# The 512-wide aggregation: one round of 17 gathered tiles per block becomes 15 tiles and a loop of single tiles

## The edit

The first 15 tiles of each of the 46 blocks (1,920 edges) are now loaded, gathered and multiplied without an inner loop, with their counts worked out from the step. What is left, from `min(first + 1920, next block's first)` to the next block's first, goes 128 edges at a time through an inner loop on each engine, with one buffer each for record, one-hot and rows; the overflow edges of the four table blocks use that loop too (128 at a time, no longer 32). The first tile of a block opens the PSUM sum, and the matmul with zeros that did so is gone. VectorE works out the starts of the rests once, at the beginning of the layer. The quarters are 4, 4, 4 and 3 tiles.

```diff
+WT = 15
+RW = WT * P
...
-                QUARTERS = [(0, 4), (4, 8), (8, 12), (12, T)]
+                QUARTERS = [(0, 4), (4, 8), (8, 12), (12, WT)]
...
                     return (i - (PAIRS - TABLED)) % 2 if isinstance(i, int) and i >= PAIRS - TABLED else s
+
+                def round_of(s, i):
+
+                    if isinstance(i, int) and i >= PAIRS - TABLED:
+                        return (PAIRS - TABLED) + (i - (PAIRS - TABLED)) // 2
+                    return i
+
+                def filled_of(s, i):
+
+                    if isinstance(i, int) and i >= PAIRS - TABLED:
+                        return 2 * (PAIRS - TABLED) + (i - (PAIRS - TABLED))
+                    return 2 * i + s
...
-                        ends = [first_edge[0:1, bass.ds(b + e, 1)] for e in range(2)]
+                        ends = [rest_from[0:1, bass.ds(b, 1)], first_edge[0:1, bass.ds(b + 1, 1)]]
...
+                def load_records(engine, s, i):
+                    if tabled(s, i):
+                        return
+                    t, r = record_of(s, i), round_of(s, i)
+                    lo = engine.value_load(first_edge[0:1, bass.ds(block_at(s, i), 1)], min_val=0, max_val=E)
+                    engine.wait_ge(round_gathered[t], r + 1)
+                    engine.dma_start(record[t][:, 0:WT, :].rearrange("p j c -> p (j c)"),
+                                     edges[bass.ds(lo, RW), :].rearrange("(p j) c -> p (j c)", j=WT)).then_inc(record_loaded[t], 16)
+
+                def load_own(engine, s, i):
+                    engine.wait_ge(own_used[s], i + 1)
+                    engine.dma_start(own[s][:, :], block_rows(table, block_at(s, i))).then_inc(own_loaded[s], 16)
...
+                    sp.wait_ge(rest_ready, 1)
+
+                    def load_rest(s, i):
+                        lo, hi = rest_range(sp, s, i)
+                        with sp.Fori(lo, hi, P) as at:
                             sp.wait_ge(few_used, few_of(sp, few) + 1)
-                            sp.dma_start(few_record[:, :], edges[bass.ds(at, OV), :]).then_inc(few_loaded, 16)
+                            sp.dma_start(few_record[:, :], edges[bass.ds(at, P), :]).then_inc(few_loaded, 16)
                             sp.reg_add(few, few, 1)
 
                     def load_block(s, i):
-                        lo, hi = edge_range(sp, s, i)
-                        if tabled(s, i):
-                            load_few(lo, hi)
-                        else:
-                            t = record_of(s, i)
-                            with sp.Fori(lo, hi, RE) as at:
-
-                                sp.wait_ge(round_gathered[t], count_of(sp, rounds[t]) + 1)
-                                sp.dma_start(record[t][:, :, :].rearrange("p j c -> p (j c)"),
-                                             edges[bass.ds(at, RE), :].rearrange("(p j) c -> p (j c)", j=T)).then_inc(record_loaded[t], 16)
-                                sp.reg_add(rounds[t], rounds[t], 1)
-                        sp.wait_ge(own_used[s], i + 1)
-                        sp.dma_start(own[s][:, :], block_rows(table, block_at(s, i))).then_inc(own_loaded[s], 16)
+                        load_records(sp, s, i)
+                        load_rest(s, i)
+                        load_own(sp, s, i)
...
-                    def gather_few(lo, hi):
-                        with pool.Fori(lo, hi, OV) as at:
+                    def gather_rest():
+                        lo, hi = [pool.snap(reg, min_val=0, max_val=E) for reg in bounds]
+                        with pool.Fori(lo, hi, P) as at:
                             before = few_of(pool, few)
                             wait_apart(pool, few_loaded, before * 16 + 16, 16)
                             pool.indirect_dma_start(
@@ -2249,35 +2261,32 @@
                             pool.reg_add(few, few, 1)
 
                     def gather(s, i):
-                        lo, hi = [pool.snap(reg, min_val=0, max_val=E) for reg in bounds]
                         if tabled(s, i):
-                            gather_few(lo, hi)
+                            gather_rest()
                             keep(load_next(s, i))
                             return
                         t = record_of(s, i)
-                        with pool.Fori(lo, hi, RE) as at:
-                            wait_apart(pool, record_loaded[t], count_of(pool, rounds[t]) * 16 + 16, 16)
-                            before = count_of(pool, filled)
-                            for q, (j0, j1) in enumerate(QUARTERS):
-
-                                wait_apart(pool, quarters_used, before * NQ + q + 1, 1)
-                                for j in range(j0, j1):
-                                    pool.indirect_dma_start(
-                                        out=gathered[:, j * w:(j + 1) * w], out_offset=None, in_=table,
-                                        in_offset=bass.IndirectOffsetOnAxis(ap=record[t][:, j, 0:1], axis=0),
-                                    ).then_inc(rows_gathered[q], 16)
-                                    if j == QUARTERS[2][1]:
-                                        found = load_next(s, i)
-                            pool.reg_add(rounds[t], rounds[t], 1)
-                            pool.reg_add(filled, filled, 1)
+                        found = None
+                        wait_apart(pool, record_loaded[t], round_of(s, i) * 16 + 16, 16)
+                        for q, (j0, j1) in enumerate(QUARTERS):
+
+                            wait_apart(pool, quarters_used, filled_of(s, i) * NQ + q + 1, 1)
+                            for j in range(j0, j1):
+                                pool.indirect_dma_start(
+                                    out=gathered[:, j * w:(j + 1) * w], out_offset=None, in_=table,
+                                    in_offset=bass.IndirectOffsetOnAxis(ap=record[t][:, j, 0:1], axis=0),
+                                ).then_inc(rows_gathered[q], 16)
+                                if j == QUARTERS[2][1]:
+                                    found = load_next(s, i)
+                        gather_rest()
                         keep(found)
 
-                    keep(edge_range(pool, 0, 0))
+                    pool.wait_ge(rest_ready, 1)
+                    keep(rest_range(pool, 0, 0))
                     over_steps(pool, [(gather, 0)])
...
+                    dve.tensor_copy(first_f[:, :], first_edge[:, :]).then_inc(rest_steps, 1)
+                    dve.wait_ge(rest_steps, 1)
+                    dve.scalar_tensor_tensor(rest_f[:, :], first_f[:, 0:BLOCKS], float(RW), first_f[:, 1:BLOCKS + 1],
+                                             ALU.add, ALU.min).then_inc(rest_steps, 1)
+                    dve.wait_ge(rest_steps, 2)
+                    dve.tensor_copy(rest_from[:, :], rest_f[:, :]).then_inc(rest_ready, 1)
+                    dve.wait_ge(rest_ready, 1)
+
+                    def onehots(s, i):
+                        if tabled(s, i):
+                            return
+                        t, r = record_of(s, i), round_of(s, i)
+                        dve.wait_ge(record_loaded[t], r * 16 + 16)
+                        dve.tensor_scalar(relative[t][:, 0:WT], record[t][:, 0:WT, 1].bitcast(F32),
+                                          minus_base[:, bass.ds(block_at(s, i), 1)], None, ALU.add).then_inc(relative_ready[t], 1)
+                        dve.wait_ge(relative_ready[t], r + 1)
+                        if not isinstance(i, int) or filled_of(s, i) > 0:
+                            dve.wait_ge(quarters_used, filled_of(s, i) * NQ)
+                        for j in range(WT):
+                            last = dve.tensor_scalar(onehot[t][:, j, :], column[:, 0:NB], relative[t][:, j:j + 1], None, ALU.is_equal)
+                        last.then_inc(onehot_ready[t], 1)
+
+                    def onehot_rest(s, i):
+                        lo, hi = rest_range(dve, s, i)
+                        with dve.Fori(lo, hi, P) as at:
                             before = few_of(dve, few)
                             dve.wait_ge(few_loaded, before * 16 + 16)
                             dve.wait_ge(few_used, before + 1)
                             dve.tensor_scalar(few_relative[:, :], few_record[:, 1:2].bitcast(F32),
-                                              minus_base[0:OV, bass.ds(block_at(s, i), 1)], None, ALU.add).then_inc(few_placed, 1)
+                                              minus_base[:, bass.ds(block_at(s, i), 1)], None, ALU.add).then_inc(few_placed, 1)
                             dve.wait_ge(few_placed, before + 1)
-                            dve.tensor_scalar(few_onehot[:, :], column[0:OV, 0:NB], few_relative[:, :], None,
+                            dve.tensor_scalar(few_onehot[:, :], column[:, 0:NB], few_relative[:, :], None,
                                               ALU.is_equal).then_inc(few_ready, 1)
                             dve.reg_add(few, few, 1)
-
```

(109 more changed lines are left out.)

## The program it belongs to

```python
def _gin_conv(h, src, dst, w, b, eps, n_nodes):
    agg = jax.ops.segment_sum(h[src], dst, num_segments=n_nodes)
    return ((1.0 + eps) * h + agg) @ w + b
...
h = jax.nn.relu(_gin_conv(x, src, dst, w1, b1, eps1, n))   # 256 -> 512
h = jax.nn.relu(_gin_conv(h, src, dst, w2, b2, eps2, n))   # 512 -> 512, rows gathered are 512 wide
return _gin_conv(h, src, dst, w3, b3, eps3, n)             # 512 -> 256
```

## The kernel as it stood

| | |
|---|---|
| median of 3 executions | 4933.23 us (4924.62 to 4957.58) |
| profiled execution: its time, its span | 4915.14 us, 4913.5 us |
| wide layer's gathers (L2265) | 782 between 3114.9 and 4294.2 us |
| from 3500 to 3800 us: busy PE, DVE, ACT, POOL | 246.89, 82.77, 29.01, 196.39 us of 300 |
| the same stretch: granted clock, DMA share, rate | 0.94, 0.69, 209 GB/s |

### Profiler output for the unedited kernel

The page is one execution under the profiler, slowest core; times in us unless marked ns, Lnnn a source line. Parts: engine busy times, 40 slices in busy tenths (PEclk is TensorE's granted clock), DMA queues, the critical chain, the costliest instruction groups (busy, mean ns, idle before and its releaser), DMA issues. The chain is left out here.

```text
span 4913.5 us, 70593 instructions
## 1 busy us (share of the span) xinstructions
PE 3771.6 (77%) x15851; PEld 2469.0 (50%) x15852; DVE 2211.5 (45%) x7809; ACT 1420.7 (29%) x2721; POOL 2669.0 (54%) x4165
## 2 busy tenths in 40 slices
PE   3886635656556655885899999688888888889999
PEld 1233324444444444775677777344444434357777
DVE  6996756666667666345111121222222222222223
ACT  3982222222222222235344444100000000033433
POOL 6780066666666665013544444266666666645664
PEclk9999967777777777985999999799999999989999
DMA  4442133333333333026766666477666676646665
GB/s 138 175 184 75 55 86 93 93 91 93 93 94 94 94 93 83 0 59 173 202 190 201 184 183 195 136 211 214 209 208 208 207 212 205 200 150 191 202 197 177
DMA packets 347069, 730.73 MB, mean 149 GB/s; under 512 B 78000, under 2 KB 171822, under 8 KB 342578
## 3 DMA queue, kind: packets, MB, share of 16 engines
q0 software_dynamic: 176144, 461.72, 33.4%
q10 hardware_dynamic: 100802, 157.63, 10.2%
q1 hardware_dynamic: 69980, 109.80, 6.6%
HBM read 622.28 MB, written 106.64 MB: 148 GB/s over the span
## 5 line engine op out<-in xcount | busy, mean ns | idle before, releaser
L901 POOL DMA_INDIRECT a_gathered<-table,record x850 | 810.2, 953 | 669.8 <-issue 369.8
L2265 POOL DMA_INDIRECT l_gathered<-table,record x782 | 757.4, 969 | 473.4 <-issue 272.6
L2455 PE MATMUL bank<-l_gathered,l_onehot 128*125 128x512 f32 x1564 | 759.9, 638 | 200.8 <-DMA l_gathered<-table,record 106.8
L1829 POOL DMA_INDIRECT l_gathered<-table,record x578 | 547.4, 947 | 478.4 <-PE bank L2037 218.3
L1250 PE MATMUL bank<-a_gathered,a_onehot 128*125 128x264 f32 x1700 | 569.1, 493 | 105.3 <-DVE a_gathered L1054 70.7
L2455 PEld LDWEIGHTS bank<-l_gathered,l_onehot 128*125 128x125 f32 x1564 | 304.7, 201 | 634.7 <-issue 461.0
L1943 ACT ACTIVATE l_part<-l_packed 128x1000 fp32r<-128x1000 bf16 (+1 forms) x396 | 411.9, 1070 | 563.7 <-DMA l_packed<-adjacency 194.5
L1250 PEld LDWEIGHTS bank<-a_gathered,a_onehot 128*125 128x125 f32 x1700 | 393.3, 243 | 207.2 <-issue 76.5
L2018 PE MATMUL bank<-rows_first,l_part 125*125 125x512 f32 x1650 | 407.5, 406 | 35.2 <-ACT l_part L1943 35.2
L2018 PE MATMUL bank<-rows_last,l_part 125*125 125x512 f32 x1650 | 398.5, 399 | 22.7 <-ACT l_part L1943 16.6
L2018 PEld LDWEIGHTS bank<-rows_first,l_part 125*125 125x125 f32 x1650 | 309.1, 188 | 127.3 <-issue 44.4
(11 more groups left out here) (282 smaller groups left out, 5658.2 us busy)
## 6 DMA issues: line engine op xcount, KB each, us to landing
l_packed<-adjacency ACTq DMA_DIRECT2D x264, 250.0 KB
adjacency<-d_stage SPq DMA_DIRECT2D x33, 1562.5 KB
l_packed<-adjacency ACTq DMA_DIRECT2D x132, 281.2 KB
l_gathered<-table,record POOLq DMA_INDIRECT x1360
a_gathered<-table,record POOLq DMA_INDIRECT x850
table<-rows_first POOLq DMA_DIRECT2D x50, 250.0 KB, 3.5
table<-l_work ACTq DMA_DIRECT2D x50, 250.0 KB
l_source_rows<-table ACTq DMA_DIRECT2D x50, 250.0 KB
```

The source lines that it names most:

```text
L901: pool.indirect_dma_start(out=gathered0[s][:, j * TW:(j + 1) * TW], out_offset=None, in_=table0, in_offset=bass.IndirectOffsetOnAxis(ap=re ...
L1829: pool.indirect_dma_start(out=gathered[g][:, j, :], out_offset=None, in_=table, in_offset=bass.IndirectOffsetOnAxis(ap=record[k.t][:, j, 0 ...
L2265: pool.indirect_dma_start(out=gathered[:, j * w:(j + 1) * w], out_offset=None, in_=table, in_offset=bass.IndirectOffsetOnAxis(ap=record[t] ...
L2455: last = pe.matmul(total[0:NB, 0:w], onehot[t][:, j, :], rows[:, j, :], start=False, stop=(j == T - 1), skip_group_check=True)
```

## Measured

The kernel needs nearly the same time, 0.35% more.

The changed kernel takes 4954.86 us (median of 42 executions, 4939.43 to 4985.31), the kernel before on the same chips 4940.18 us. The ratio is 1.0035, with a 95% interval of 1.0025 to 1.0045: about 17 us slower, with 12 to 22 us inside the interval (the two medians are 14.7 us apart). The median before is 7 us above the 4933.23 us of the three executions that the forecast started from.

The account below looks back on a forecast made before the run. The prediction took POOL (GpSimd) to set the pace in the wide layer, with PE's shorter work off the path. It summed 4933 - 51 (fewer gathers) + 55 (second rest tiles) to about 4935 us, range 4865 to 5010 us.

Parts of the forecast that it names:

- fewer gathers at GpSimd's pace: Wide layer, POOL: gathers start 1.25 us apart; some 741 gathers in place of 782, 41 x 1.25 = 51 us less.
- the second rest tile: Six or seven of 46 blocks need two: POOL stalls 8 to 9 us on single buffers, 6.4 times, 55 us more.
- The chain: POOL's stall: first rest tile landed (4.0 us), multiplied by PE (0.9 us), next record come (2 to 3.5 us), plus semaphores.
- The reading of the gap: POOL between blocks: 3.8 to 4.0 us is the cost of leaving one inner loop and entering the next; left at 3.9.
- The way to a faster kernel: Main pass: straight code shortens the gap from 3.9 to about 2 us, saving 90 us, near 4850 us; faster by over 1% 0.22.
- The prediction's way to slower: Each block: a gap on either side of the rest loop, about 2 us more a block; chance of slower by over 1% 0.30.

## Review

### Why the prediction was right

The forecast was 4935 us (its terms add up to 4937) and a change of less than 1%; measured were 4954.86 us against 4940.18 us before, a ratio of 1.0035. The kernel did not move much because a gain and a somewhat larger loss met: some 50 us saved on gathers, some 70 us lost to second rest tiles and in the last blocks. The main cause of the loss is the single buffer for a rest tile, the 128 edges that are left after a block's first 1,920 (record, one-hot and rows): whatever comes second to it waits for the whole chain of multiplying the first, loading the next record and gathering with it. With the second rest tile of six blocks left out, the ratio to the kernel before was 0.9924 instead of 1.0035, and the layer 52.3 us shorter.

**The gain: fewer gathers at GpSimd's pace.** The prediction said that GpSimd starts a gather each 1.25 us and that a block takes 17 of them and a gap of 3.8 us, so that 41 tiles less are worth 51 us. The blocks with one rest tile fell from 25.1 to 23.8 us, and with the second tiles out the first 42 blocks, each a tile shorter, took 49.1 us less than before, where 42 x 1.25 is 52.5. The term was right to a few us. There were 40 tiles less and not 41, since a block with 1,892 edges still gets a rest tile: the loop passes its body at least once.

**The loss: the second rest tile.** The prediction priced the stall at 8 to 9 us for 6.4 blocks, 55 us, beside the tile's own gather. Six blocks have one. Leaving them out gave 52.3 us (46.6 us for the five in the middle, 5.0 us for the one near the end), and 7.5 us of that are the six gathers themselves; so the stalls proper came to 45 us, 7.5 us each, and the term was 10 us too high. By the changed kernel's own trace the five blocks in the middle are 7 to 12 us longer than their neighbours, a stall of 9.3 us each on average, so 8 to 9 us lies between the two counts.

The chain is the one that the prediction named, but its first link was read wrongly. The prediction had 4.0 us until the first tile's rows are landed and 0.9 us to multiply it, 4.9 us in all. In block 13 it took 8.5 us, from the end of the first tile's gather at 3502.73 to the end of its matmul at 3511.20. The rows were there by 3505, after which the DMA engines stood still; TensorE was multiplying the block's main tiles until 3510.18. Then came the record (issued at 3511.38, in use at 3513.71), and GpSimd had stood for 10.98 us. Over the six blocks it stood 7.7 to 12.1 us: 10.8 to 12.1 where TensorE had paused for 3.7 to 4.6 us before its last eleven main tiles, 7.7 and 7.8 where its pauses were 0.9 to 1.4 us. So what a second tile costs here follows how far TensorE trails the gathers, and not how long a gather takes to land.

**The term that was missing: the last eight blocks.** The sum put them at nothing, and this is the larger part of why it came out too low (7 us more are the kernel before, 4940.18 us and not 4933.23): with the second tiles left out they still took 20.3 us more than before, though four of them had a gather less. There the four table blocks, which are summed from a table and gather only their overflow edges, alternate with gathered ones. Before, only the table blocks used the small buffer, four gathers in all, and GpSimd had no wait for their records. Now each neighbour has a rest tile in the same buffer, so the table block's record is loaded only after the neighbour's matmul: GpSimd waited 7.6 to 10 us each time. In addition, VectorE now makes the rest one-hot behind two other stages of its step and no longer ahead of them. From the start of block 42's gathers to the next layer's first matmul it took 133.7 us before and 159.0 us after, of which 5 are the second tile of block 46. With own buffers for the table blocks it took 141.9 us, with VectorE's order put back 154.3 us, with both 132.0 us. The buffer is the larger part, 17 to 22 us; the order is worth 5 to 10, part of which may be the difference between two chips. The price of the order is not a fixed one: in the kernel with 17 straight tiles, where nothing but the table blocks uses the small buffer, TensorE waited 9.5 to 13.8 us for three of the late one-hots and the tail took 162.4 us, in an execution 30 us above that kernel's median. So the 5 to 10 us are shown only for kernels with a rest tile in every block.

**The reading of the gap.** The prediction took GpSimd's gap of 3.8 us at each block for the cost of leaving the inner loop, and kept it in the sum because one loop stays. The gap did stay, with a median of 3.6 us over 40 blocks, but the reason was wrong: with 17 straight tiles and no inner loop in the gathered blocks the median was 3.7 us, and the kernel took 0.9993 of the time before (0.9974 to 1.0012). That the term came out right is luck: its size was carried over from a row, and its reason did not hold. The way to a faster kernel that the prediction named, straight code that shortens the gap and saves 90 us, is not there. What makes the gap is not settled. The profile names TensorE in one block and something remote in the next, at the same length. In a few blocks the pause stood ahead of a later quarter of the rows' buffer and not at the block's start, so it need not belong to the change of blocks.

**The rival that falls.** The prediction's way to slower was a gap around the rest loop in every block. With 16 tiles at once each block has exactly one rest tile and 17 gathers, and the middle of the layer took 978.5 us, against 978.2 before. The loop, its bounds and its record cost nothing there.

What this leaves for the layer: 49.1 us gained in the first 42 blocks, 52.3 us lost to second tiles, 20.3 us lost in the last eight blocks without them, net 23.5 us in the profiled executions; the ratio gives 12 to 22 us for the whole kernel. The range of 4865 to 5010 us was wide enough to hold the sum with or without the missing term, so the total alone would not have shown the gap in it.

### What to carry to other kernels

A remainder that is split off into single tiles with one buffer is cheap while each round has exactly one: then its record is loaded a round ahead (here 18 us before its gather). Count how many rounds need two, and look at where rounds of another kind share the buffer, often at the end of a loop; each such pair costs the whole chain from matmul to record to gather, here 7.6 to 12.1 us in which GpSimd stands, against 1.25 us for the tile. To price it, start from when the multiplying engine will reach the first tile, not from when its rows land. When a loop stage moves to the end of an engine's step, look at what it now waits behind in the first and last steps too, not only in the steady state.

### What the runs showed of the hardware and was not expected

The loop over the rest runs its body at least once: with 16 tiles at once there were 50 rest gathers where 10 were called for, and 17 gathers per block as before.

TensorE's granted clock was low after its waits. These are stretches of the changed kernel around block 13's second rest tile (length; busy time and count of PE, PEld, DVE, ACT and POOL; PE clock; DMA share; GB/s):

```profile
3498.00:3505.00 7.00, 6.99 (x10) 2.94 (x11) 0.00 (x0) 0.00 (x0) 3.79 (x4) 0.62 0.70 210
3505.00:3511.00 6.00, 6.00 (x15) 2.44 (x13) 0.00 (x0) 0.00 (x0) 0.00 (x0) 1.00 0.00 0
3511.00:3517.00 6.00, 0.21 (x1) 0.00 (x0) 1.62 (x4) 0.00 (x0) 0.94 (x1) 0.71 0.33 92
3517.00:3519.20 2.20, 1.85 (x2) 0.72 (x3) 1.89 (x10) 0.00 (x0) 0.94 (x1) 0.50 0.00 0
```

In the first stretch, right behind a wait of 3.86 us, it was 0.62 on average, and the last eleven main tiles took 12.2 us (1.1 us each) where block 14's last nine took 7.7 us (0.86 each). At 1.00 (2.4 GHz) the two matmul records of a rest tile took 1.02 us. After 6.14 us without work the granted clock was 0.50 (1.2 GHz), and the same two took 2.07 us. The DMA engines moved nothing while GpSimd waited (share 0.00 from 3505 to 3511 us): with its gathers held up, no transfer of another engine was under way either.

GpSimd's gap at the start of a block is nearly the same whether the code around it is a loop or straight, and with 15, 16 or 17 tiles at once: its median over 40 blocks was 3.75 us before, 3.6 us in the changed kernel, 3.9 us with 16 tiles at once and 3.7 us with 17 straight tiles.
